# Batch 3's inverse roots on VectorE, SyncE's table and weight loads in turn, and the step plan spread over nine steps

**Profiler page.** How to read it: one execution, slowest core, us unless ns; L and a number is a source line. 1 busy time by engine, 2 the same in 40 slices (tenths; PEclk the granted TensorE clock), 3 DMA queues, 4 the chain that set the end, 5 groups by cost and what they waited for, 6 DMA issues and landing times.

```text
span 139.8 us, 3273 instructions
## 1 busy us (share of the span) xinstructions
PE 116.5 (83%) x865; PEld 101.4 (73%) x865; DVE 72.6 (52%) x327; ACT 69.0 (49%) x220; POOL 93.7 (67%) x120
## 2 busy tenths in 40 slices
PE   6859999989889999985899999868999999994000
PEld 6749899848545495555799999748999999993000
DVE  1388599973948739615344555541443232231572
ACT  3215646189586662330566565534665656663000
POOL 4099489659888777877787778787667576667100
PEclk9999999999999999999999999999999999999655
DMA  3799920212113131899649971599899899216894
GB/s 82 210 332 371 380 64 0 75 37 62 58 41 118 41 112 58 238 335 332 190 123 269 342 268 60 162 281 304 282 328 332 259 318 319 73 40 226 244 353 152
DMA packets 22290, 27.52 MB, mean 197 GB/s; under 512 B 3218, under 2 KB 13330, under 8 KB 22146
## 3 DMA queue, kind: packets, MB, share of 16 engines
q1 hardware_dynamic: 19282, 21.40, 49.2%
q0 software_dynamic: 2272, 4.72, 9.6%
q10 hardware_dynamic: 720, 1.21, 2.4%
HBM read 19.42 MB, written 6.85 MB: 188 GB/s over the span
## 4 chain that ended last, share of the span: by engine, by line
POOL 27%; PE 24%; issue 17%; DMA 16%; DVE 7%; SPq 6%; ACT 2%; POOLq 0%; ACTq 0%
POOL results L484 16%; PE bank_O L1198 10%; PE bank_X L1217 5%; DMA xT<-in_xT 5%; POOL table L422 5%; DMA xt<-table 4%; DMA got<-results 4%; DMA results<-rows,xt 3%; SPq L311 2%; POOL r L410 2%; POOL r L406 2%; PE bank_O L1047 1%; PE bank_L L1191 1%; PE bank_X L1113 1%; PE bank_O L1120 1%
## 5 line engine op out<-in xcount | busy, mean ns | idle before, releaser
L1198 PE MATMUL bank_O<-hTt,w_step 128*128 128x128 f32 x312 | 41.3, 275 | 0.0
L422 POOL DMA_INDIRECT table<-rows,slot x32 | 31.4, 982 | 10.6 <-issue 8.7
L1198 PEld LDWEIGHTS bank_O<-hTt,w_step 128*128 128x128 f32 x312 | 37.9, 192 | 0.1
L949 DVE TENSOR_TENSOR xs<-sgT,bank_O 128x256 f32<-128x256 f32 x39 | 16.4, 421 | 37.6 <-PE bank_O L1198 25.4
L484 POOL DMA_INDIRECT results<-rows,xt x23 | 22.0, 957 | 10.7 <-ACT rows L614 10.1
L1217 PE MATMUL bank_X<-w_down,xs 128*128 x156 | 24.0, 277 | 0.9 <-DVE xs L949 0.9
L1217 PEld LDWEIGHTS bank_X<-w_down,xs 128*128 128x128 f32 x156 | 20.5, 192 | 1.2 <-issue 1.2
L484 POOL DMA_INDIRECT results<-hT,xt x16 | 16.1, 1008 | 4.9 <-issue 3.4
L1102 PE MATMUL bank_O<-hT,w_own 128*128 128x512 f32 x30 | 15.2, 615 | 1.4 <-ACT sgT L550 0.8
L607 ACT ACTIVATE sgT<-bank_O 128x256 f32<-128x256 f32 x39 | 14.9, 383 | 1.9 <-PE bank_O L1198 0.7
L614 ACT ACTIVATE rows<-bank_X,xt 128x128 f32<-128x128 f32 x23 | 8.5, 368 | 11.8 <-PE bank_X L1217 11.8
(11 more groups left out here) (156 smaller groups left out, 178.9 us busy)
## 6 DMA issues: line engine op xcount, KB each, us to landing
w_step<-in_w_up SPq DMA_DIRECT2D x39, 256.0 KB, 5.0
xt<-table SPq DMA_DIRECT2D x39, 66.0 KB, 4.5
got<-results SPq DMA_DIRECT2D x8, 256.0 KB, 4.8
xs<-in_x SPq DMA_DIRECT2D x4, 256.0 KB, 5.4
w_down<-in_w_dn SPq DMA_DIRECT2D x1, 1024.0 KB, 8.0
rows<-rows SPq DMA_DIRECT2D x4, 256.0 KB, 2.7
xT<-in_xT SPq DMA_DIRECT2D x3, 256.0 KB, 5.9
out<-xb ACTq DMA_DIRECT2D x3, 256.0 KB, 3.1
```

The costliest lines, as they stand in the source:

```text
L422: pool.indirect_dma_start(out=table, out_offset=bass.IndirectOffsetOnAxis(ap=slot[:, b, k, j:j + 1], axis=0), in_=rows[:, b, k, j, :], in_ ...
L949: dve.tensor_tensor(aT[s % 4], sg[s % 2], bW[s % 2][:, 0:I], ALU.mult).then_inc(ea_d, 1)
L1198: ins = pe.matmul(to[:, c * P:(c + 1) * P], w_step[s % U][:, first + c * P:first + (c + 1) * P], hTt[s % 2][:], start=True, stop=True)
```

**Old kernel.**

| | us |
|---|---|
| median of 3 runs (lowest to highest) | 143.51 (142.74 to 146.42) |
| the profiled execution's own time | 141.59 |
| its span | 139.8 |
| busy PE / PEld / DVE / ACT / POOL | 116.5 / 101.4 / 72.6 / 69.0 / 93.7 |
| granted TensorE clock, mean, share of full speed | 0.967 |

**Task.**

```python
x = x + attention(layernorm(x), ctx, ctx, mask)      # x (4, 512, 128), ctx (4, 77, 128), then layernorm * gamma + beta
h = layernorm(x)
probs = sigmoid(h @ Wr.T + rb)                        # 8 experts
scores, idx = top_k(probs, 2)
y = silu(h @ Wg_s.T) * (h @ Wu_s.T) @ Wd_s.T          # shared expert, inner width 256
for e in range(8):                                    # each token's two experts
    y = y + cw[..., e:e+1] * (silu(h @ Wg[e].T) * (h @ Wu[e].T) @ Wd[e].T)
out = x + y                                           # float32 throughout
```

**Modification.**

1. Batch 3's `r2` and `r3` come from VectorE: a first guess out of the float's bits, then three Newton steps, ten operations each dependent on the one before. GpSimd's two `pow` calls for that batch go.
2. VectorE takes `shared_product(2)` ahead of `norm(3)`, and batch 3's second root and `row_shift(3)` behind `routed(2)`. ScalarE takes `h_rows(3)` and the copies behind `gate_shared(4)` and `take_y(0)`; TensorE transposes batch 3's rows behind `shared_up(5, 1)` and runs `router(3)` behind `shared_down(1)`.
3. SyncE issues the weight loads of steps 0 and 1 and then their table loads, and from step 2 on one table load and one weight load in turn. The shared expert's down weights have a semaphore of their own. The final counts are read inside the loop.
4. The plan of steps 8 to 38 is worked out in loop steps 0 to 8 rather than 0 to 13; the four shared sums come in steps 11 to 17 rather than 14 to 23.

```diff
...
 LAST = STEPS - (G - 1) * U
 EARLY = (B - 1) * J * K + E - 1
 SEG = 2 * E
-ADDS = (14, 17, 20, 23)
+ADDS = (11, 13, 15, 17)
 
 
 def bass_xattn_moe(nc, x, xT_in, ctxT_in, mask, gamma, beta, w_up, w_dn, wr, rb, out):
...
         step_row = sb("step_row", [P, STEPS])
         step_row_i = sb("step_row_i", [P, STEPS], I32)
         minus_half = sb("minus_half", [P, J])
+        guess = sb("guess", [P, 2, J], I32)
+        root_sq = sb("root_sq", [P, 2, 3, J])
+        root_go = sb("root_go", [P, 2, 3, J])
+        root_y = sb("root_y", [P, 2, 2, J])
         dest_i = sb("dest_i", [P, B, K, J], I32)
         fill_i = sb("fill_i", [P, E + PADS], I32)
         fill = sb("fill", [P, E + PADS, ROW])
...
         xT_in_d = [sem(f"xT_in{b}") for b in range(B)]
         mask_in = [sem(f"mask_in{b}") for b in range(B)]
         we_in = [sem(f"we_in{u}") for u in range(U)]
-        c_in, small_in, ws_in, wd_in = sem("c_in"), sem("small_in"), sem("ws_in"), sem("wd_in")
+        c_in, small_in, ws_in, ws_down_in, wd_in = (sem(n) for n in ("c_in", "small_in", "ws_in", "ws_down_in", "wd_in"))
 
         zeroed, const_ready, iotas, const_f = sem("zeroed"), sem("const_ready"), sem("iotas"), sem("const_f")
         dest_set, fill_set, gone_start = sem("dest_set"), sem("fill_set"), sem("gone_start")
...
         eps2_d, v2_d, r2_d = (sem(n) for n in ("eps2_d", "v2_d", "r2_d"))
         x1_d, st3_d, mv3_d, v3_d, r3_d, shift_d, h_d = (
             sem(n) for n in ("x1_d", "st3_d", "mv3_d", "v3_d", "r3_d", "shift_d", "h_d"))
+        root = sem("root")
         h2_in = [sem(f"h2_in{b}") for b in range(B)]
 
         rt_ps, ex_d, ex1_d, probs_d = (sem(n) for n in ("rt_ps", "ex_d", "ex1_d", "probs_d"))
...
                 sp.dma_start(xT[:, b], xT_in[:, b]).then_inc(xT_in_d[b], 16)
                 sp.dma_start(masks[:, b], msk[b]).then_inc(mask_in[b], 16)
             sp.dma_start(w_own[:], w_up[:, E * 2 * I:]).then_inc(ws_in, 16)
-            sp.dma_start(w_down[:, E * I:], w_dn[:, E * I:]).then_inc(wd_in, 16)
+            sp.dma_start(w_down[:, E * I:], w_dn[:, E * I:]).then_inc(ws_down_in, 16)
             sp.dma_start(w_down[:, 0:E * I], w_dn[:, 0:E * I]).then_inc(wd_in, 16)
 
             def registers(values, most):
...
 
             sp.wait_ge(plan_ready, 1)
             e = numbers(0)
-            for u in range(U):
+            firsts = registers(row_i[0:1, 0:U], TABLE - P)
+            for u in range(2):
                 load_weights(u, e[u])
-            firsts = registers(row_i[0:1, 0:U], TABLE - P)
             sp.wait_ge(table_written[0], 16 * K * TILES[0])
-            for u in range(U):
+            for u in range(2):
                 load(u, firsts[u])
+            for u in range(2, U):
+                load(u, firsts[u])
+                load_weights(u, e[u])
 
             sp.wait_ge(pad_ready, 1)
             firsts = registers(pad_i[0:1, 0:E], (E - 1) * CAP + N)
             for n in range(E):
                 sp.dma_start(table[bass.ds(firsts[n], P), :], fill[:, n, :]).then_inc(pads_written, 16)
 
+            times = []
             for s in range(U, STEPS):
                 if s in FIRST:
                     g = FIRST.index(s)
...
                     firsts = registers(row_i[0:1, s:min(s + U, STEPS)], TABLE - P)
                 load(s, firsts[s % U])
                 load_weights(s, e[s % U])
-            sp.wait_ge(ends_ready, 1)
-            times = [sp.value_load(ends_i[0:1, u:u + 1], min_val=16, max_val=16 * len(range(u, STEPS, R))) for u in range(R)]
+                if s == STEPS - R:
+                    sp.wait_ge(ends_ready, 1)
+                if s >= STEPS - R:
+                    u = s - (STEPS - R)
+                    times.append(sp.value_load(ends_i[0:1, u:u + 1], min_val=16, max_val=16 * len(range(u, STEPS, R))))
 
             res = results[0:DUMP, :].rearrange("(k b p j) d -> k b p (j d)", k=K, b=B, j=J)
 
...
             scatter(0, 0, range(1, J))
             x1_root(2)
             scatter(0, 1, range(2))
-            values_root(3)
             scatter(0, 1, range(2, J))
-            x1_root(3)
             scatter(1, 0, range(J))
             scatter(1, 1, range(J))
 
...
                                    accum_out=sq[:, b, j:j + 1]).then_inc(sq_d, 1)
 
             def h_rows(b):
-                act.wait_ge(r3_d, b + 1)
+                if b < B - 1:
+                    act.wait_ge(r3_d, b + 1)
+                else:
+                    act.wait_ge(root, 20)
                 act.wait_ge(shift_d, b)
                 for j in range(J):
                     act.activation(rows[:, b, 0, j, 0:D], base[:, b, j], ACT.Identity, scale=r3[:, b, j:j + 1],
...
             take("h", 2)
             gate_shared(3)
             router_exponent(2)
+            gate_shared(4)
+            take_y(0)
             h_rows(3)
             take("h", 3)
+            gate_shared(5)
             router_exponent(3)
-            gate_shared(4)
-            take_y(0)
-            gate_shared(5)
             take_y(1)
             gate_shared(6)
             take_y(2)
...
 
             def norm(b):
 
-                dve.wait_ge(r2_d, b + 1)
+                if b < B - 1:
+                    dve.wait_ge(r2_d, b + 1)
+                else:
+                    dve.wait_ge(root, 10)
                 dve.wait_ge(xb_ready, b + 1)
                 for j in range(J):
                     dve.scalar_tensor_tensor(base[:, b, j], pv(b, j, 0), r2[:, b, j:j + 1], xb[:, b, j],
...
                     dve.tensor_scalar(rows[:, b, 0, j, 0:D], base[:, b, j], mv3[:, b, j, 0:1], r3[:, b, j:j + 1],
                                       ALU.subtract, ALU.mult).then_inc(h_d, 1)
 
+            def inverse_root(n, to, src):
+
+                at = 10 * n
+                dve.tensor_scalar(guess[:, n], src.bitcast(I32), -0.5, 1597463007.0, ALU.mult, ALU.add).then_inc(root, 1)
+                for i in range(3):
+                    y = guess[:, n].bitcast(F32) if i == 0 else root_y[:, n, i - 1]
+                    dve.wait_ge(root, at + 3 * i + 1)
+                    dve.tensor_tensor(root_sq[:, n, i], y, y, ALU.mult).then_inc(root, 1)
+                    dve.wait_ge(root, at + 3 * i + 2)
+                    dve.scalar_tensor_tensor(root_go[:, n, i], root_sq[:, n, i], -0.5, src, ALU.mult, ALU.mult).then_inc(root, 1)
+                    dve.wait_ge(root, at + 3 * i + 3)
+                    dve.scalar_tensor_tensor(to if i == 2 else root_y[:, n, i], root_go[:, n, i], 1.5, y,
+                                             ALU.add, ALU.mult).then_inc(root, 1)
+
+            def values_root():
+                dve.wait_ge(v2_d, B)
+                inverse_root(0, r2[:, B - 1], v2[:, B - 1])
+
+            def x1_root():
+                dve.wait_ge(v3_d, B)
+                inverse_root(1, r3[:, B - 1], v3[:, B - 1])
+
             def row_shift(b):
 
-                dve.wait_ge(r3_d, b + 1)
+                if b < B - 1:
+                    dve.wait_ge(r3_d, b + 1)
+                else:
+                    dve.wait_ge(root, 20)
                 dve.wait_ge(mv3_d, J * (b + 1))
                 dve.scalar_tensor_tensor(shift[:, b], mv3[:, b, :, 0], -1.0, r3[:, b], ALU.mult, ALU.mult).then_inc(shift_d, 1)
 
...
             row_shift(2)
             value_sum(3)
             shared_product(1)
+            values_root()
+            shared_product(2)
             norm(3)
-            shared_product(2)
-            row_shift(3)
             shared_product(3)
             dve.wait_ge(plan_zero, 4)
             plan_tiles(0)
             routed(2)
+            x1_root()
+            row_shift(3)
             placed(2)
             plan_experts(0)
             shared_product(4)
...
             for s in range(STEPS + 1):
                 if s == 0:
                     plan_tiles(1)
-                if s == 1:
                     plan_experts(1)
-                if s == 2:
-                    plan_rows(1)
-                if s == 3:
-                    plan_left(1)
                 if s >= 1:
                     multiply(s - 1)
+                if s == 1:
+                    plan_rows(1)
+                    plan_left(1)
+                if s == 2:
+                    plan_took(1)
+                    plan_done(1)
+                    order_counts()
+                if s == 3:
+                    order_rest()
+                    order_sums()
                 if s == 4:
-                    plan_took(1)
+                    order_ends()
+                    order_passed()
                 if s == 5:
-                    plan_done(1)
+                    order_hops()
                 if s == 6:
-                    order_counts()
-                    order_rest()
+                    order_numbers()
                 if s == 7:
-                    order_sums()
+                    order_hopped()
                 if s == 8:
-                    order_ends()
+                    order_experts()
+                    order_rows()
```

(27 more changed lines are left out.)

**Predicted.** The prediction took TensorE to bound the kernel before and after; +2.3 us for the loop's start, -1.8 for step 18's wait and near 0 at the end gave +0.5, or 144.0 us, range 141.0 to 146.6.

**After the run.** The edit cost 5.3% of the run time.

The changed kernel takes 150.25 us (148.01 to 151.38, four runs) against 144.37 us before (142.74 to 146.42, four runs). The ratio of times is 1.0534, 95% interval 1.0447 to 1.0621: the change makes the kernel slower by about 5%. The ratio is taken over the executions in the faster of the two states in which the kernels ran, two of the four of the changed kernel; by the two medians it would be 1.041. The changed kernel's profiled execution took 148.01 us, with a span of 145.9 us, 6.1 us over that of before.

A forecast was written before the change was run, and what follows sets the result against it.

The forecast's parts named there:

- two idle stretches on TensorE of 2.3 us each: Before the loop: one awaiting batch 3's shifted rows, some 2.3 us; one awaiting batch 3's routing before its places, another 2.3.
- start the loop 2.3 us later: TensorE reaches the loop near 69.3 us instead of 65.3; its first products began near 67.5 before, so +2.3 us.
- the shift of the rows: VectorE's shift of batch 3's rows, behind the second routing, moves from 45.62 us to about 51.7.
- the block behind the second stretch: TensorE's block ahead of the loop that began at 56.66 us before resumes at about 60.9.
- A root: Batch 3 on VectorE: dependent small operations start 0.20 us apart, so each root costs about 2.0 us.
- the wait that it made for the norm: Batch 3 ahead of the loop: the first VectorE root replaces a 1.52 us wait and puts the norm about 1 us later.
- the wait for table rows at step 18: TensorE in the loop: a 1.82 us wait, ending late because of the third plan, goes; booked as -1.8 us.
- both waits: TensorE's waits for table rows at the loop's first step, 1.38 us, and step 18, 1.82 us; both expected to go.
- the late plan: In the loop: the third plan comes late, so step 18's wait ends late; finishing the plan in step 8 helps remove it.
- the scatters would limit the loads: GpSimd's last table scatter, at 80.15 us before, no longer limits the loads unless the loop starts later.
- way to over 2% slower: Longer idle stretches and a later loop delay GpSimd's scatters, step 18 still waits: 147.0 us; chance of over 2% slower 0.21.
- its terms, 144.0, 1.8 and 0.8: Slower case: the 144.0 us forecast, plus 1.8 us not won at step 18 and another 0.8 us of routing delay.

**Why the prediction failed: register reads in SyncE's loop, and a clock that fell.**

The prediction was 144.0 us, no change that matters, with a range up to 146.6; the kernel took 150.25 (144.37 before), a ratio of 1.0534.

**The main cause, which the prediction had no term for.** The change reads 16 final counts, one in each of the last 16 steps of SyncE's loop, where they had stood behind it. The prediction took no time for that. A read lengthens SyncE's step by 0.57 us: from one table load to the next it took 1.04 us before and 1.61 us in the changed kernel, while TensorE needs 1.45 us for a step. So SyncE, which was ahead of TensorE, became the engine that sets the pace of the last third, and TensorE waited for table rows four times. With nothing undone but this, the ratio to the kernel before fell from 1.0534 to 1.0145, the time from 150.25 to 145.2 us, and the stretch from the loop's first to its last transpose from 59.5 to 54.9 us. With batch 3's roots back on GpSimd and its order undone as well, the same edit moved the ratio from 1.0272 to 0.9886. It is worth 3.9 points both times, give or take about one, and is the larger of the two losses; the spans of the profiled executions fell by 4.7 and 4.4 us.

**Batch 3 late: the shape right, the size not.** The prediction said that the second root of batch 3, behind the routing of batch 2, would make two idle stretches on TensorE of 2.3 us each and start the loop 2.3 us later (by its own figures, 69.3 us against rows that came at 66.69, it is 2.6). The stretches came, 2.33 and 2.37 us, the shift of the rows moved to 51.24 us where 51.7 was forecast, and the block behind the second stretch began at 60.12 us where 60.9 was. The loop began 4.7 us later all the same. The step that failed is the price of idle time: the prediction counted a stretch at its own length. The granted clock fell to 0.50 at the end of the second stretch and stayed there to 66 us, and six products took 5.47 us instead of 2.92 and the sixteen matmuls behind them 2.27 instead of 1.95: 2.9 us together. By these rows the loop would have begun an estimated 1.8 us later than before without the lower clock. With matmuls on ones in the stretches they took 2.92 again, which shows that the idle time was the cause. With half as many of them, the counts read behind the loop, the loop began 2.7 us sooner; the whole time did not get shorter by it (ratio 1.0194 against 1.0145 without them), so the clock's share of the final time stays open. In that execution the end hung on SyncE, which read the counts between its last load and its first read-back. The Trainium skill, in TensorE: Matmul & The Clock Gate, section "What's actually happening", says that a gate lets through a share of the clock's pulses by how busy the array has been; the trace agrees, with 1.00 ahead of the second stretch and 0.50 behind it.

Putting the roots back on GpSimd and batch 3 back in its order won 2.6 points (1.0534 to 1.0272), and 2.6 again with the counts read behind the loop (1.0145 to 0.9886). With both roots on VectorE, but the second one right behind the norm, the ratio was 1.0386: the place of the second root is part of the loss, and doing the roots on VectorE seems to be another, as the loop then still began 3.5 us later than with GpSimd's. That second part is argued more than shown, because VectorE also took a product of the shared expert ahead of the norm there, which it does not with the roots on GpSimd. A root was forecast at 2.0 us of VectorE and took 1.99, ten operations of four elements that start 0.20 us apart; that term was right. The Trainium skill, in VectorE: DVE Perf Modes, section "The TRN2 errata", says that instructions reading SBUF pay a fixed extra cost on this chip; the rows agree in that 4 elements take 0.16 us and 64 take 0.22. GpSimd did the same `pow` in one call of 1.04 us, and the wait that it made for the norm was 1.52 us, so the wait that went was shorter than the 2 us of VectorE that replaced it.

**The early plan and the loads in turn.** The prediction took off 1.8 us for the wait for table rows at step 18. That wait went, but not for its reason, so that this term came true by luck: in the changed kernel SyncE issued the table load of step 16 at 91.11 us, 3.5 us later than before, and the rows came in time only because the loop had begun 4.7 us later. With batch 3 back in its order and the loop on time, step 18 waited 1.01 us again; with the counts read behind the loop as well it was step 19, for 0.46 us. Alone, without the late batch 3 and the reads, the rest of the change makes the kernel about 1% faster (0.9886, interval 0.9796 to 0.9975). It brings less than both waits because the plan of steps 16 to 38, although written 7.1 us sooner, is only one of two conditions: the loads of step 16 also wait for batch 3's scatters. In the trace before, SyncE waited 5.1 us for those and then 1.5 us for the plan; with only this part of the change left it waited 3.0 us for the scatters and not for the plan, and issued the load at 87.2 us against 87.6. The prediction blamed the late plan for the whole wait, and took it that the scatters would limit the loads only if the loop started later; they did so with the loop on time.

The points add up: 0.989 for the part that helps, 0.026 for batch 3 and 0.039 for the reads make 1.054. That says no more than that the reads cost the same with batch 3 late and on time.

The prediction's way to over 2% slower was that the idle stretches come out longer and step 18 still waits. That did not happen: the stretches were as long as forecast, and what waited were steps behind 24. (It put that case at 147.0 us; its terms, 144.0, 1.8 and 0.8, make 146.6.)

**What to carry to other kernels.**

Price every instruction that moves into a loop on the engine that issues its transfers, however small: compare the engine's period with it to that of the engine it feeds (1.04 us became 1.61 against 1.45), and put what is only needed at the end behind the loop. It is not free there either: the 16 reads behind the loop held SyncE's first read-back of results until 128.44 us, 10.3 us after its last weight load, and left only 0.7 us of waiting for results. Look at what comes next on that engine. For an idle stretch of TensorE, count its length and allow for what the products behind it would cost at half the clock; not every stretch is followed by it. When one condition of a wait is made earlier, look up the others before booking the gain.

**What the runs showed of the hardware.**

- A read of one SBUF value into a SyncE register shows 0.28 us in the profile but lengthened SyncE's step by 0.57 us (1.61 less 1.04 us). Sixteen in a row, read behind the loop, started 0.59 us apart (118.5 to 127.4 us). Issuing a transfer shows 0.33 us, and the next one starts 0.52 us after it.
- Of two idle stretches of TensorE in the changed kernel, the first, of 2.33 us, was followed by the full clock (1.00), and the second, of 2.37 us, by 6 us at the lower one (0.50), though TensorE was busy in them. With the second root early on VectorE a single stretch of 2.21 us was followed by the lower clock: two products took 1.92 us instead of 1.02. So the length of a stretch alone did not tell whether the clock fell.
